# Last attention, from the reciprocals of its sums on, by tile and in banks of its own; last expert's products by tile; instruction order and filling anew

### Which function is being tuned?

```python
x = x + tanh(g_xattn[0]) * cross_attention_16_heads_l2_normed_squared(layernorm(x), ctx)
x = x + tanh(g_ffn[0])   * fp4_ffn(layernorm(x))            # blocks of 16, width 352
x = x + tanh(g_xattn[1]) * masked_cross_attention(layernorm(x), ctx, mask)
x = x + tanh(g_ffn[1])   * L1_ffn(layernorm(x))

def L1_ffn(src):                                            # where the change acts
    q, k, v = src @ Wq + bq, src @ Wk + bk, src @ Wv + bv   # 16 heads of 8
    probs = softmax(q_heads @ k_heads.T * HEAD_DIM ** -0.5)
    x = ln(src + (probs @ v_heads) @ Wo + bo, ln1_g, ln1_b)
    gates = softmax(x @ gW + gb); w = the two largest gates, else 0   # 8 experts
    ff = sum over e of w[e] * (relu(x @ W1[e] + b1[e]) @ W2[e] + b2[e])
    return ln(x + ff, ln2_g, ln2_b)
```

### Which lines change?

The last attention works by tile: reciprocal (s_r), spread to columns (s_rx), turn and copy (s_rT), scaling (s_o), residual (s_b), projection (s_o), norm (n5, r5, x5) and the turn of the result (e_xT) each have one stage per tile. Tile t keeps its unscaled products in bank 2t, and its turned reciprocals and then its residual and projection in bank 2t+1; the gate's logits move from bank 2 to bank 1. The last expert's second product is a stage of its own for each tile, and its second tile goes to bank 0. The lists of order are new on all engines but SyncE's (TensorE's is shown), and so is the list of filling, 99 products in place of 94.

```diff
+        def y_at(g, e, t):
+
+            return bank(g, 0 if (e, t) == (E - 1, T - 1) else y_bank(e), t * P, P)
+
...
+                def r5(g, t):
+
+                    after(pl, "VectorE", "n5", g, 3 * t + 2)
+                    pl.tensor_tensor(rstd[:, 4, g, t:t + 1], mv[:, 4, g, t, 1:2], mhalf[:, 0:1], ALU.pow)\
+                        .then_inc(done["GpSimd"][g], 1)
+
...
-                def s_rx(g, k):
-                    after(act, "VectorE", "s_r", g)
-                    on_columns(g, rcx, sm4)
-
-                def s_rT(g, k):
-                    after(act, "TensorE", "s_rT", g)
-                    copy(g, rc4[:, g], bank(g, 1))
-
-                def e_xT(g, k):
-                    after(act, "TensorE", "e_xT", g)
-                    copy(g, xmT[:, g], bank(g, 0))
+                def s_rx(g, t):
+                    after(act, "VectorE", "s_r", g, t)
+                    copy(g, rcx[:, g, t].rearrange("p (x d) -> p x d", d=HD), rep(sm4[:, g, t], 2, HD))
+
+                def s_rT(g, t):
+                    after(act, "TensorE", "s_rT", g, t)
+                    copy(g, rc4[:, g, P * t:P * t + P], bank(g, 2 * t + 1, 0, P))
+
+                def e_xT(g, t):
+                    after(act, "TensorE", "e_xT", g, t)
+                    copy(g, xmT[:, g, P * t:P * t + P], bank(g, 2 * t, 0, P))
...
-                def s_r(g, k):
-                    after(ve, "VectorE", "s_u", g, T - 1)
-                    end(g, ve.reciprocal(sm4[:, g], sm4[:, g]))
-
-                def s_o(g, k):
-                    after(ve, "TensorE", "s_av", g, T - 1)
-                    after(ve, "ScalarE", "s_rT", g)
-                    end(g, ve.tensor_tensor(oT4[:, g], bank(g, 0), rc4[:, g], ALU.mult))
+                def s_r(g, t):
+                    after(ve, "VectorE", "s_u", g, t)
+                    end(g, ve.reciprocal(sm4[:, g, t], sm4[:, g, t]))
+
+                def s_o(g, t):
+                    tok = slice(P * t, P * t + P)
+                    after(ve, "TensorE", "s_av", g, t)
+                    after(ve, "ScalarE", "s_rT", g, t)
+                    end(g, ve.tensor_tensor(oT4[:, g, tok], bank(g, 2 * t, 0, P), rc4[:, g, tok], ALU.mult))
 
                 def g_l(g, k):
 
-                    logits = bank(g, 2, 0, T * E).rearrange("p (t e) -> p t e", t=T)
+                    logits = bank(g, 1, 0, T * E).rearrange("p (t e) -> p t e", t=T)
...
-                    after(ve, "TensorE", "e_y", g, e)
+                    after(ve, "TensorE", "e_y", g, E if k == E * T - 1 else e)
...
-                    end(g, ve.scalar_tensor_tensor(out=acc[:, g, t, :], in0=bank(g, y_bank(e), t * P, P),
+                    end(g, ve.scalar_tensor_tensor(out=acc[:, g, t, :], in0=y_at(g, e, t),
...
-                n5 = affine(5, in_bank(2), xg, xm, row("ln1_g"), lambda g, t: row("ln1_b"), "x5")
+                def n5(g, k):
+
+                    t, step = divmod(k, 3)
+                    if step == 0:
+                        after(ve, "TensorE", "s_o", g, t)
+                        last = ve.bn_stats(st[:, 4, g, t, :], bank(g, 2 * t + 1, 0, P))
+                    elif step == 1:
+                        after(ve, "VectorE", "n5", g, k - 1)
+                        last = ve.bn_aggr(mv[:, 4, g, t, :], st[:, 4, g, t, :])
+                    else:
+                        after(ve, "VectorE", "n5", g, k - 1)
+                        last = ve.tensor_scalar(mv[:, 4, g, t, 1:2], mv[:, 4, g, t, 1:2], EPS, None, ALU.add)
+                    end(g, last)
+
+                def x5(g, k):
+
+                    t = k % T
+                    if k < T:
+                        after(ve, "VectorE", "n5", g, 3 * t + 1)
+                        end(g, ve.scalar_tensor_tensor(out=xg[:, g, t, :], in0=bank(g, 2 * t + 1, 0, P),
+                                                       scalar=mv[:, 4, g, t, 0:1], in1=row("ln1_g"),
+                                                       op0=ALU.subtract, op1=ALU.mult))
+                    else:
+                        after(ve, "VectorE", "x5", g, t)
+                        after(ve, "GpSimd", "r5", g, t)
+                        end(g, ve.scalar_tensor_tensor(out=xm[:, g, t, :], in0=xg[:, g, t, :],
+                                                       scalar=rstd[:, 4, g, t:t + 1], in1=row("ln1_b"),
+                                                       op0=ALU.mult, op1=ALU.add))
...
-                        at = P * t + S * b
+                        at = 2 * BANK * t + S * b
...
-                def s_rT(g, k):
-                    after(pe, "ScalarE", "s_rx", g)
-
-                    after(pe, "ScalarE", "s_t", g, 0)
-                    turned(g, bank(g, 1), rcx)
-
-                def s_b(g, k):
+                def s_rT(g, t):
+                    after(pe, "ScalarE", "s_rx", g, t)
+
+                    after(pe, "ScalarE", "s_t", g, t)
+                    end(g, pe.transpose(bank(g, 2 * t + 1, 0, P), rcx[:, g, t, :], ident))
+
+                def s_b(g, t):
 
                     after(pe, "GpSimd", "s_sb", g)
-                    after(pe, "ScalarE", "s_t", g, 1)
-                    end(g, mm(bank(g, 2), ident, flat(srcb[:, g]), True, False))
-
-                def s_o(g, k):
-                    after(pe, "VectorE", "s_o", g)
-                    back(g, bank(g, 2), oT4, wdir[:, FWO, :])
-
-                def e_xT(g, k):
-                    after(pe, "VectorE", "x5", g, 2 * T - 1)
-                    turned(g, bank(g, 0), xm)
+                    after(pe, "ScalarE", "s_rT", g, t)
+                    end(g, mm(bank(g, 2 * t + 1, 0, P), ident, srcb[:, g, t], True, False))
+
+                def s_o(g, t):
+                    after(pe, "VectorE", "s_o", g, t)
+                    end(g, mm(bank(g, 2 * t + 1, 0, P), oT4[:, g, P * t:P * t + P], wdir[:, FWO, :], False, True))
+
+                def e_xT(g, t):
+                    after(pe, "VectorE", "x5", g, T + t)
+                    end(g, pe.transpose(bank(g, 2 * t, 0, P), xm[:, g, t, :], ident))
 
                 def g_b(g, k):
 
                     pe.wait_ge(ld_rows, 16)
                     after(pe, "GpSimd", "cleared", WEIGHTS, 1)
-                    after(pe, "VectorE", "x5", g, 2 * T - 1)
-                    end(g, mm(bank(g, 2, 0, T * E), ones[0:1, :], rep(rows[0:1, R_GB:R_GB + E], 1, T), True, False))
+                    after(pe, "VectorE", "x5", g, 0)
+                    end(g, mm(bank(g, 1, 0, T * E), ones[0:1, :], rep(rows[0:1, R_GB:R_GB + E], 1, T), True, False))
 
                 def g_l(g, k):
-                    after(pe, "ScalarE", "e_xT", g)
+                    after(pe, "ScalarE", "e_xT", g, T - 1)
                     pe.wait_ge(ld_gate, 16)
                     for t in range(T):
-                        last = mm(bank(g, 2, E * t, E), xmT[:, g, P * t:P * t + P], gw_s[:], False, t == T - 1)
+                        last = mm(bank(g, 1, E * t, E), xmT[:, g, P * t:P * t + P], gw_s[:], False, t == T - 1)
                     end(g, last)
...
-                def e_y(g, e):
+                def e_y(g, k):
+                    e = min(k, E - 1)
                     after(pe, "ScalarE", "e_h", g, FCH * e + FCH - 1)
+                    if k == E:
+                        after(pe, "ScalarE", "e_h", g, FCH * (E - 1) - 1)
                     if e == 0:
                         pe.wait_ge(ld_w2, 16 * PARTS)
 
                         after(pe, "ScalarE", "g_t", g)
+                    elif e == 1:
+                        after(pe, "VectorE", "g_l", g, 1)
                     elif e == 2:
                         after(pe, "VectorE", "e_y", g, 2 * T - 1)
                     elif e == 3:
                         after(pe, "VectorE", "e_b", g)
                     elif e > 3:
                         after(pe, "VectorE", "e_y", g, T * (e - 2) + T - 1)
-                    for t in range(T):
+                    for t in range(T) if k < E - 1 else (k - E + 1,):
                         for c in range(FCH):
-                            last = mm(bank(g, y_bank(e), t * P, P), hid[:, g, e % 2, c, P * t:P * t + P],
+                            last = mm(y_at(g, e, t), hid[:, g, e % 2, c, P * t:P * t + P],
...
 ORDER = {
     "TensorE": """
-        a_k.0:0 a_xT.0:0 a_q.0:0 a_k.0:1 a_ssq.0:0 a_v.0:0 a_ssk.0:0 a_s.0:0 a_s.1:0 a_sh.0:0 a_sh.1:0
-        a_v.0:1 c_k.0:0 a_rqT.0:0 a_av.0:0 a_av.1:0 a_xT.0:1 a_q.0:1 a_r.0:0 a_o.0:0 c_v.0:0 c_m.0:0
-        a_ssq.0:1 w_t.0:2 w_t.1:2 w_t.2:2 f_xT.0:0 f_xT.1:0 a_s.1:1 a_ssk.0:1 f_gu.0:0 f_gu.1:0 a_sh.1:1
-        a_s.0:1 a_sh.0:1 f_r.0:0 c_k.0:1 a_r.0:1 a_rqT.0:1 a_av.0:1 a_av.1:1 c_v.0:1 f_r.1:0 a_o.0:1
-        f_hT.0:0 f_dn.0:0 f_hT.1:0 f_dn.1:0 c_xT.0:0 f_xT.1:1 c_m.0:1 c_s.0:0 f_gu.1:1 f_xT.0:1 c_pT.0:0
-        c_av.0:0 f_gu.0:1 s_xT.0:0 f_r.1:1 s_k.0:0 s_q.0:0 s_v.0:0 s_s.0:0 s_s.1:0 s_sh.0:0 s_sh.1:0
-        f_r.0:1 f_hT.0:1 f_hT.1:1 f_dn.0:1 f_dn.1:1 c_xT.0:1 s_t.0:0 c_s.0:1 s_t.1:0 c_pT.0:1 s_av.0:0
```

(100 more changed lines are left out.)

35 lines of the change are left out of this document (removed).

### Where does the old version spend its time?

How to read it: one execution, slowest core, us unless ns; L and a number is a source line. 1 busy time by engine, 2 the same in 40 slices (tenths; PEclk the granted TensorE clock), 3 DMA queues, 4 the chain that set the end, 5 groups by cost and what they waited for, 6 DMA issues and landing times.

```text
span 117.6 us, 2972 instructions; the slowest of 8 cores (114.3 to 117.6 us)
## 1 busy us (share of the span) xinstructions
PE 103.3 (88%) x1109; PEld 80.8 (69%) x1109; DVE 82.9 (70%) x266; ACT 60.5 (51%) x153; POOL 33.5 (28%) x54
## 2 busy tenths in 40 slices
PE   6987799878999768999987788999999999999930
PEld 4556777746767644677585556769989899998820
DVE  0424839967599997999999777589967382638672
ACT  1355068687476663428258734727882438522500
POOL 4200449580891232353004024800000100001111
PEclk9999656999999999999999999999999999999995
...
DMA packets 4415, 5.14 MB, mean 44 GB/s; under 512 B 1192, under 2 KB 2992, under 8 KB 4400
## 3 DMA queue, kind: packets, MB, share of 16 engines
...
q10 hardware_dynamic: 704, 0.52, 1.8%
...
## 4 chain that ended last, share of the span: by engine, by line
PE 60%; issue 13%; DVE 7%; DMA 7%; ACT 4%; POOL 4%; SPq 1%; ACTq 1%; POOLq 0%; DVEq 0%
PE ps L923 54%; DMA wraw<-in_ffn 7%; PE ps L930 2%; POOL rstd L261 2%; PE ps L1212 1%; DVE wax L651 1%; DVE hT L704 1%; POOL hT L327 1%; DVE st L591 1%; ACT hqT L488 1%; ACTq L193 1%; POOL xhb L297 1%; PE ps L1116 1%; PE ps L1098 1%; DVE src L606 1%
## 5 line engine op out<-in xcount | busy, mean ns | idle before, releaser
L354 ACT ACTIVATE PT<-ps,const 128x256 f32<-128x256 f32 x32 | 13.2, 466 | 11.4 <-PE ps L923 11.4
L923 PE MATMUL ps<-xmT,w_s 128*128 128x256 f32 x64 | 16.9, 387 | 0.0
L923 PEld LDWEIGHTS ps<-w_s,PT 128*128 128x128 f32 x128 | 15.9, 192 | 1.0 <-ACT PT L354 0.3
L923 PE MATMUL ps<-w_s,PT 128*128 128x128 f32 x128 | 16.4, 276 | 0.1
L923 PE MATMUL ps<-zeros 128*128 128x256 bf16 x94 | 14.6, 307 | 1.1 <-POOL zeros L228 1.1
L261 POOL TENSOR_TENSOR rstd<-mv,mhalf 128x2 f32<-128x2 f32 x10 | 7.4, 740 | 26.3 <-DVE mv L598 25.9
L923 PEld LDWEIGHTS ps<-zeros 128*128 128x128 bf16 x94 | 9.9, 109 | 3.5 <-POOL zeros L228 1.1
L923 PEld LDWEIGHTS ps<-xmT,w_s 128*128 128x128 f32 x64 | 11.0, 190 | 1.5 <-issue 0.4
L873 DVE SCALAR_TENSOR_TENSOR acc<-ps,wgt,acc 128x128 f32<-128x128 f32 x28 | 8.8, 344 | 3.2 <-PE ps L923 2.9
L268 POOL TENSOR_TENSOR rstd<-mv,mhalf 128x1 f32<-128x1 f32 x4 | 2.2, 558 | 21.4 <-DVE mv L890 16.4
L354 ACT ACTIVATE xT<-ps 128x256 f32<-128x256 f32 x6 | 2.3, 384 | 8.4 <-PE ps L930 7.6
...
## 6 DMA issues: line engine op xcount, KB each, us to landing
...
```

Of the source, the lines that this page charges most:

```text
L354: act.activation(dst, source, f, **kw).then_inc(done["ScalarE"][g], 1)
L923: return pe.matmul(o, l, r, start=start, stop=stop)
```

### What were the times without the change?

| | |
|---|---|
| median of 3 runs | 119.6 us (118.97 to 119.76) |
| the profiled execution's own time | 119.48 us |
| its span on the slowest core (core 5) | 117.6 us |
| spans of the other cores | 114.3 to 115.8 us; core 4: 114.7 us |
| mean granted TensorE clock | core 5: 0.960; the others 0.986 to 0.999; core 4: 0.996 |
| TensorE busy (core 5) | 103.3 us, 88% of the span |
| of that, filling with zeros | 94 matmuls, 14.6 us |
| VectorE, ScalarE, GpSimd busy | 82.9, 60.5, 33.5 us |

### What happened to the run time?

The kernel now needs 2.2% more time.

Four runs of the changed kernel lie between 120.8 and 122.89 us, with a median of 121.75 us. On the same chip the kernel before took 119.28 us (118.16 to 119.76). The ratio is 1.0223, with a 95% interval of 1.0144 to 1.0302. The profiled execution took 122.40 us, and its longest span is 120.5 us.

What follows compares the result with a forecast made beforehand. The prediction took TensorE to set the pace where the change acts, with only its idle time and filling to save. Savings of 0.5, 0.3 and 0.3 us made 1.1 us less: 118.5 us, range 116.6 to 120.5 us.

Steps and rivals of the forecast that it cites:

- no net change in the likeliest case: Start of the kernel: filling moved from query sums and first scores to other places was taken to cost or win nothing.
- up to 2 us to win: Start, slowest core, 12 to 20 us: if the dip of the granted clock goes, up to 2 us more are won.
- The sentence for the other side: Start: without 10 filling products the clock falls on more cores, 2.5 us lost, 121.0 us; over 1% slower had chance 0.17.
- The last attention by tile: First group's last attention: a chain carrying one tile's operation instead of two saves 0.5 us; the second group gains nothing.
- The last expert by tile: End of the kernel: the last expert's first tile accumulates while TensorE works on the second, 0.3 us less.
- The late filling: 5 filling products dropped before the second group's values, 2 added ahead of the first expert's product: about 0.3 us less.
- the late terms: Last attention, filling behind the start and last expert: savings of 0.5, 0.3 and 0.3 us, together 1.1 us less.

### Why was the prediction wrong?

**The main cause.** The prediction was 118.5 us, 1.1 us less than 119.6 us; measured were 121.75 us, 2.2% slower than the kernel before (1.0144 to 1.0302). The loss comes for the most part from the new order and filling of the start, up to the first gate product of the fp4 network. The slowest core reached that product at 32.74 us instead of 30.36 us, 2.4 us later. From there to the end it was 87.7 to 87.8 us on every core instead of 87.2 to 87.3 us, 0.5 us more. Runs show the same: with the order and filling of the start put back, the changed kernel took 118.59 us, 0.9994 of the kernel before. (The 0.5 us are still there, as a median span of 116.15 us against 115.6 us; the time of the slowest core hides them, as the kernel before more often had a core with a dip of the clock.) With only the new start, the kernel before took 121.87 us, 1.0254, and from the first gate product on 87.2 to 87.3 us as before. With the new attention, experts and late order behind the old order, it took 119.63 us, 1.0072.

**The step that failed.** The prediction took the start "as no net change in the likeliest case". It looked there only at the fillings that move and at one core's clock, and gave the reordered lists of four engines no price at all, though the change says that they are new. Beside that it saw up to 2 us to win, if the dip of the clock went. That core's dip from 12 to 20 us did go. Others came between 16 and 24 us, on five cores where it had been one, and the start cost 2.4 us.

**What the start costs: the order.** Cores without a dip took 117.5 to 117.6 us, where all but the slowest had taken 114.3 to 115.8 us. From the first scores to the output projection it is 9.36 us instead of 7.37 us, then 7.77 instead of 6.67 us to the turn of the quantised input; the scores start at 10.5 to 11.1 us instead of 11.4 to 12.8 us, which takes back a part. TensorE still idles for 1.82 us behind the 12 filling products on such a core, so these are not in the way. What is late is VectorE's and GpSimd's side. The reduction of the weights starts at 11.34 us and no longer at 10.22 us, GpSimd ends the weights at 24.20 and no longer at 22.12 us, and the operations of the two engines now lie on each other: the masked values took 1.70 us instead of 0.86 us, the normalised input 1.59 us instead of 0.62 us. VectorE now makes the masked values ahead of the reciprocals that TensorE waits for. With this, the scores' tiles and two early products moved back, 1.2 us were won up to the output projection and given back before the quantised input, and the kernel still took 1.031 of the time before. Which of the moves carries the loss stays open. With a fifth entry moved back, on GpSimd, it took 1.075; with the weights' reduction and scaling at their old places instead, 124.82 us against 118.25 us. With TensorE's and ScalarE's start put back and VectorE's and GpSimd's as changed, 1.035 was measured; the opposite was not run. Putting back the whole is the only edit that took the loss away.

**The filling and the clock.** The sentence for the other side said that without the 10 filling products ahead of the first scores the clock falls on more cores, which would make 121.0 us. With only the filling changed the kernel did take 1.025 of the time before: TensorE waited 0.98 us ahead of the query sums, then the granted clock was 0.50, which is the lower of its two levels (1.2 GHz), and the scores took 3.19 us instead of 1.88 us. In the changed kernel this didn't happen, as its scores took 1.85 us on core 5 and 1.86 us on core 0, the slowest; that 121.0 us lies near 121.75 us is luck. The slowest cores there, 0 and 7, end 2.9 us after cores 5 and 3, which had no dip. Only 0.55 us of that came up behind the first scores, where an idle stretch of 1.98 us was followed by a granted clock of 0.57 from 20 to 24 us. The other 2.4 us came up ahead of the scores, where products lasted up to 1.8 times as long. A pair over 128x256 took 1.19 us instead of 0.67 us; a pair of that shape took 1.19 us as well where the record showed a granted clock of 0.50. The record shows 1.00 here, so that the clock was low is worked out from the durations, and why it was low on these cores stays open. The kernel before had a slowest core as well, 2.4 us behind the median of its others by its dip, so this excess takes the place of another and adds 0.5 us at most.

The new order needs its filling: with the old amounts at the old entries it left a gap of 3.20 us and took 1.055. New filling alone costs 2.5%, the new order alone 5.5%, both together 2.5%, so the two parts don't add up.

**The last attention by tile (predicted -0.5 us).** It won a little less, and not where the prediction saw it. From the reciprocals to the first expert product it was 7.78 us instead of 8.17 us, 0.39 us less. But the prediction put half of TensorE's idle time between 60 and 70 us at the end of this attention, by a wait of 0.44 us of the projection's weight load. TensorE was at the residual's product while the load waited. On the core that the prediction read, 1.17 of the 1.63 idle us are two waits of the other group's second attention (0.56 us behind 61.7 us and 0.61 us ahead of 66.0 us). And the stretch ahead of the reciprocals became 0.79 us longer, so that the first expert product was reached 0.40 us later, counted from the turn of the attention's input.

**The last expert by tile (predicted -0.3 us).** Right: from the last expert product to the end of the span it was 4.56 to 4.65 us on the eight cores instead of 4.84 to 4.98 us, 0.23 us less on the pair compared above.

**The late filling (predicted -0.3 us).** By the rate that the prediction used, 14.6 us for 94, three products fewer are 0.5 us and not 0.3 us. And the two that were added ahead of the first expert's second product stand where TensorE is full. The prediction had that TensorE bounds from 80 us on, and this is its other side: there every product more is paid for, 0.28 us for these two. From the first expert product to the end of the last, TensorE was busy for 38.66 us instead of 37.80 us, and the stretch grew by 1.04 us on all eight cores. The other 0.8 us stay open; the split products took 0.90 us where the whole ones had taken 0.87 us. This, the 0.40 us ahead of it and the 0.23 us of the end give +1.2 us, where the prediction had -1.1 us for the late terms together. The new order between the first gate product and the attention's input, which the prediction left out, won 0.66 us, and so +0.5 us remain behind the start.

**The size.** Measured was 2.5 us more than the kernel before beside it (121.75 - 119.28). The predicted sum had no term with a plus sign, though order lists had moved on every engine but one.
